# A transformer layer of FFN, windowed attention and FFN on eight cores: twenty tiles in three stages against eighteen tiles in pairs with every weight resident

## The edit

The kernel is written anew. It works on 18 tiles, two of halo, in nine pairs. All seven weight matrices stay in SBUF in f16 and are loaded once; the second FFN's buffers lie where the Q, K and V weights were. The FFN's keys, K and Q are made feature-major (weights stationary, 256 tokens moving), so that they need no transpose. The products of the first FFN go through all eight PSUM banks in turn. Attention runs in slots, eight to a pair of tiles; a slot makes some of the projections, the scores of one group of four heads of a query tile (queries on the partitions, the window's 384 keys along the row, 32 features to a matmul, four heads on four row groups), and the value product of the group three slots earlier. VectorE adds the mask and takes each row's maximum, ScalarE takes the exponential, the DMA transposes the probabilities (1,536 columns at a time), and a column of ones beside V gives the sum. Rope and the LayerNorm's power of -0.5 move to GpSimd, the sigmoid becomes a tanh, and LayerNorm's sums come from VectorE's statistics instruction. The first two pairs of the second FFN are worked in the last slots of attention. The x, ln2, transposes and stores are all issued from the SyncE queue.

```diff
-NH, HD, DM = 16, 64, 1024
-NT = 20
...
+NH, DM = 16, 1024
+NT = 18
...
+def b_units(p, s):
+    if p <= LAST:
+        if s in (0, 2, 6, 7):
+            kind, u = ("K", s) if s < 4 else ("Q", 2 * (s - 6))
+            return [(kind, p, u), (kind, p, u + 1)]
+        if s in (3, 4):
+            return [("V", p, s - 3, 0), ("V", p, s - 3, 1)]
+    elif s in (0, 2):
+        return [("kc", p - 8, s), ("kc", p - 8, s + 1)]
+    elif s in (3, 4):
+        return [("rc", p - 8, s - 3, 0), ("rc", p - 8, s - 3, 1)]
+    elif s in (6, 7):
+        return [("vc", p - 8, s - 6, 0), ("vc", p - 8, s - 6, 1)]
+    r = 2 * p - 5 if s == 1 else 2 * p - 4
+    return [("W", r, 0), ("W", r, 1)] if 1 <= r <= 17 else []
+def group(p, s):
+    n = 8 * p + s - 16
+    return (n // 4 + 1, n % 4) if 0 <= n < 68 else None
...
+    xp = [at(f"xp{i}", [128, DM], F32, U0 + 4 * K * i) for i in range(2)]
+    kT = at("kT", [128, 8, 7 * 128], F16, U0 + 8 * K)
+    vaug = at("vaug", [128, 7, NH * 65], F16, U0 + 22528)
...
+    P = [at(f"P{i}", [128, 4 * 384], F16, U0 + 66048 + 3 * K * i) for i in range(2)]
+    PT = [at(f"PT{i}", [128, 12, 128], F16, U0 + 72192 + 3 * K * i) for i in range(3)]
...
+        def probs_t(r, g):
+            n = 4 * (r - 1) + g
+            y.wait_ge(*emptied(("S", r, g, 3)))
+            if n >= 3:
+                y.wait_ge(*full(("O", (n - 3) // 4 + 1, (n - 3) % 4)))
+            elif n == 0:
+                y.wait_ge(S["bo"], 17)
+                for i in range(2):
+                    y.wait_ge(S[f"sl2{i}"], 16 * 9)
+            y.dma_start(PT[n % 3][:, :, :], P[n % 2][:, :], transpose=True).then_inc(S[f"pt{n % 3}"], 16)
...
+        def evac_qk(key):
+            kind, p, u = key
+            i = 8 * p + u + (4 if kind == "Q" else 0)
+            lo = 128 if (kind == "Q" and p == 0) else 0
+            a.wait_ge(*full(key))
+            if i >= 4:
+                a.wait_ge(S["rope"], i - 3)
+            for b in range(2):
+                c = u + 4 * b + (8 if kind == "K" else 0)
+                last = a.activation(raw[i % 4][:, b, lo:256], bank(key)[:, 256 * b + lo:256 * (b + 1)], AF.Identity,
+                                    bias=qkb[:, c:c + 1], scale=1.0 if kind == "K" else 0.125)
+            last.then_inc(evac_sem(key), 1)
...
+        def exps(r, g):
+            n = 4 * (r - 1) + g
+            if n >= 2:
+                a.wait_ge(S[f"pt{(n - 2) % 3}"], 16 * ((n - 2) // 3 + 1))
+            elif n == 0:
+                a.wait_ge(*emptied(("va", 8, 1, 1)))
+                for i in range(2):
+                    a.wait_ge(*transposed("a", 16 + i))
+            for j in range(4):
+                i = 4 * (n % 2) + j
+                a.wait_ge(S["rowmax"], 2 * n + j // 2 + 1)
+                a.activation(P[n % 2][:, 384 * j:384 * (j + 1)], pb[j][:, 0:384], AF.Exp,
+                             bias=nmx[:, i:i + 1]).then_inc(S[f"ev{j}"], 1)
...
+        def mix_k(st, p):
+            B = bufs[st]
+            lf, xr, xk = B["ln_fm"][p % 2], B["xr"][p % 2], B["xk"][p % 2]
+            if pidx(st, p) >= 2:
+                v.wait_ge(*full(("k" + st, p - 2, 3)))
+            for c in range(8):
+                last = v.tensor_scalar(xk[:, c, :], xr[:, c, :], mu[:, 8 + c:9 + c], None, ALU.mult)
+            step(last)
+            v.wait_ge(S["dve"], own[0])
+            v.tensor_tensor(xk[:, :, :], xk[:, :, :], lf[:, :, 16:272], ALU.add).then_inc(S[f"mixk_{st}"], 1)
...
+        def gate(st, p, t, h):
+            key = ("v" + st, p, t, h)
+            x = x_at(st, 2 * p + t)[:, 512 * h:512 * (h + 1)]
+            v.wait_ge(*full(key))
+            v.wait_ge(*emptied(("r" + st, p, t, h)))
+            step(v.scalar_tensor_tensor(bank(key)[:, :], bufs[st]["r_sb"][p % 2][:, t, 512 * h:512 * (h + 1)], 1.0,
+                                        bank(key)[:, :], ALU.add, ALU.mult))
+            v.wait_ge(S["dve"], own[0])
+            v.tensor_tensor(x, bank(key)[:, :], x, ALU.add).then_inc(evac_sem(key), 1)
...
+        def maxima(r, g):
+            n = 4 * (r - 1) + g
+            kind = 1 if r == 2 else (2 if r == 17 else 0)
+            edges = AP(psum, 0, [[4096, 128], [512, 4], [256, 2], [1, 128]])
+            for j in range(4):
+                v.wait_ge(*full(("S", r, g, j)))
+            step(v.tensor_tensor(edges, edges, AP(mask, 384 * kind, [[1152, 128], [0, 4], [256, 2], [1, 128]]),
+                                 ALU.add))
+            v.wait_ge(S["dve"], own[0])
+            for b in range(2):
+                v.tensor_reduce(nmx[:, 4 * (n % 2) + 2 * b:4 * (n % 2) + 2 * b + 2],
+                                AP(psum, 1024 * b, [[4096, 128], [512, 2], [1, 384]]), AX.X, ALU.max,
+                                negate=True).then_inc(S["rowmax"], 1)
+
+        def normalise(r, g):
+            key = ("O", r, g)
+            v.wait_ge(*full(key))
+            if g == 0 and r >= 3:
+                v.wait_ge(S[f"atf{r % 2}"], 16 * ((r - 1) // 2))
+            step(v.reciprocal(rz[:, :], AP(psum, 2048 + 64, [[4096, 128], [65, 4]])))
+            v.wait_ge(S["dve"], own[0])
+            v.tensor_tensor(attn_tm[r % 2][:, 256 * g:256 * (g + 1)].rearrange("p (h d) -> p h d", d=64),
+                            AP(psum, 2048, [[4096, 128], [65, 4], [1, 64]]),
+                            AP(rz, 0, [[4, 128], [1, 4], [0, 64]]), ALU.mult).then_inc(S["ev4"], 1)
...
+        def open_bank(key):
+            b, n = FILL[key]
+            if n:
+                t.wait_ge(S[f"ev{b}"], n)
+            return pb[b]
+
+        def keys(st, p, u):
+            key = ("k" + st, p, u)
+            if u == 0:
+                t.wait_ge(S[f"mixk_{st}"], pidx(st, p) + 1)
+            if st == "a" and p == 0:
+                t.wait_ge(S[f"gwk{u}"], 16)
+            ps = open_bank(key)
+            for j in range(2):
+                for c in range(8):
+                    last = t.matmul(ps[:, 256 * j:256 * (j + 1)], wk[:, c, 128 * (2 * u + j):128 * (2 * u + j + 1)],
+                                    bufs[st]["xk"][p % 2][:, c, :], start=(c == 0), stop=(c == 7))
+            last.then_inc(S[f"full{FILL[key][0]}"], 1)
...
+        def scores(r, g):
+            sl = [kslot(r - 1), kslot(r), kslot(r + 1 if r < 17 else 1)]
+            segs = [[0, 1]]
+            for i in (1, 2):
+                if sl[i] == sl[i - 1] + 1:
+                    segs[-1][1] += 1
                 else:
+                    segs.append([i, 1])
+            t.wait_ge(S["rope"], 8 * (r // 2) + g + 5)
+            if r < 17:
+                t.wait_ge(S["rope"], 8 * ((r + 1) // 2) + g + 1)
+            for j in range(4):
+                open_bank(("S", r, g, j))
+            for si, (i0, n) in enumerate(segs):
+                for b in range(2):
+                    for j in range(4):
+                        q = qT[32 * j:32 * j + 32, g + 4 * b, 128 * (r % 4):128 * (r % 4) + 128]
+                        k = kT[32 * j:32 * j + 32, g + 4 * b, 128 * sl[i0]:128 * (sl[i0] + n)]
+                        last = t.matmul(pb[j][:, 128 * i0:128 * (i0 + n)], q, k, start=(b == 0), stop=(b == 1))
+                        if b == 1 and si == len(segs) - 1:
+                            last.then_inc(S[f"full{j}"], 1)
+        def weighted(r, g):
+            n = 4 * (r - 1) + g
+            key = ("O", r, g)
+            t.wait_ge(S[f"pt{n % 3}"], 16 * (n // 3 + 1))
+            if n == 0:
+                t.wait_ge(S["vones"], 1)
+            nb = [r - 1, r, r + 1 if r < 17 else 1]
+            if g == 0:
+                for q in nb:
+                    t.wait_ge(*emptied(("V", q // 2, q % 2, 1)))
+            ps = open_bank(key)
+            for j in range(4):
+                for i, q in enumerate(nb):
+                    last = t.matmul(ps[:, 65 * j:65 * (j + 1)], PT[n % 3][:, 3 * j + i, :],
+                                    vaug[:, kslot(q), 65 * (4 * g + j):65 * (4 * g + j + 1)],
+                                    start=(i == 0), stop=(i == 2))
+            last.then_inc(S["full4"], 1)
+        def ffn_pair(st, p):
+            for u in range(4):
+                keys(st, p, u)
+            if st == "c" and p == 3:
+                out_proj(("W", 17, 0))
+                out_proj(("W", 17, 1))
+            for i in range(2):
+                for h in range(2):
+                    recept(st, p, i, h)
+            if st == "a" and p == 2:
+                bias_product(0)
+                bias_product(1)
+            for i in range(2):
+                for h in range(2):
+                    values(st, p, i, h)
+
+        for p in range(2):
+            for u in range(4):
+                keys("a", p, u)
+        for unit in (recept, values):
+            for p in range(2):
+                for i in range(2):
+                    for h in range(2):
+                        unit("a", p, i, h)
+        for p in range(2, LAST + 1):
+            ffn_pair("a", p)
+
+        for p in range(11):
+            for s in range(8):
```

(152 more changed lines are left out.)

1418 lines of the change are left out of this document (707 added, 711 removed).

## The computation

```python
def layernorm(x): return (x - mean(x)) / sqrt(var(x) + 1e-5)
def ffn(x):                                   # x: [4, 4096, 1024]
    x_prev = shift_right_by_one_token(x)      # zero at the start
    xr = mu_r * x + (1 - mu_r) * x_prev
    xk = mu_k * x + (1 - mu_k) * x_prev
    r = sigmoid(xr @ W_r.T)
    k = square(relu(xk @ W_k.T))
    return r * (k @ W_v.T)
def attn(x):                                  # 16 heads of 64
    q, k, v = split(x @ Wqkv + bqkv)          # rope on q and k, table of 256 positions
    scores = q @ k.T / 8 + mask               # only keys within 128 tokens either way
    return softmax(scores) @ v @ Wo + bo
x = x + 0.5 * ffn(layernorm(x))
x = x + attn(layernorm(x))
x = x + 0.5 * ffn(layernorm(x))
```

## Where the time went without the edit

| | before |
|---|---|
| measured, median of 3 runs | 1625.1 us (1621.17 to 1627.14) |
| profiled execution, its span | 1621.0 us (cores 1600.3 to 1621.0) |
| TensorE busy | 957.8 us (59%), 4645 matmuls |
| VectorE busy | 610.9 us (38%) |
| ScalarE busy | 495.6 us (31%) |
| GpSimd busy | 38.4 us (2%) |
| moved by DMA | 141.04 MB, mean 87 GB/s |
| mean granted TensorE clock | 0.769 of full speed |

### Profiler output for the unedited kernel

The page is one execution under the profiler, slowest core; times in us unless marked ns, Lnnn a source line. Parts: engine busy times, 40 slices in busy tenths (PEclk is TensorE's granted clock), DMA queues, the critical chain, the costliest instruction groups (busy, mean ns, idle before and its releaser), DMA issues.

```text
span 1621.0 us, 16992 instructions; the slowest of 8 cores (1600.3 to 1621.0 us)
## 1 busy us (share of the span) xinstructions
PE 957.8 (59%) x4645; PEld 413.6 (26%) x4645; DVE 610.9 (38%) x1674; ACT 495.6 (31%) x1054; POOL 38.4 (2%) x71
## 2 busy tenths in 40 slices
PE   0067505677715545773467777676676744777566
PEld 0022202233301222332233333333333321323222
DVE  1065404444421133333133334444444425444552
ACT  0133202324212223432233333333334323342231
POOL 1000000000010000000000000000000010000000
PEclk9999757788866866775677777777777767888878
DMA  9913593432273131269421222222222382333222
GB/s 152 209 33 101 96 116 84 105 92 70 72 249 94 33 57 23 57 92 125 90 59 52 65 66 66 66 65 53 53 53 53 83 262 52 91 95 88 65 72 72
DMA packets 224363, 141.04 MB, mean 87 GB/s; under 512 B 195472, under 2 KB 197648, under 8 KB 224080
## 3 DMA queue, kind: packets, MB, share of 16 engines
q1 hardware_dynamic: 193088, 48.25, 16.5%
q0 software_dynamic: 16592, 50.08, 15.6%
q10 hardware_dynamic: 14592, 41.63, 7.4%
HBM read 86.47 MB, written 39.85 MB: 78 GB/s over the span
## 4 chain that ended last, share of the span: by engine, by line
PE 33%; DVE 24%; DMA 15%; issue 9%; ACT 8%; SPq 4%; another core or an unknown queue 4%; ACTq 2%; DVEq 1%; POOL 0%; POOLq 0%
PE pb L811 15%; PE pb L780 6%; DMA ln_fm_s<-ln_tm 5%; DMA ln2fm_s<-ln_tm 4%; PE pb L829 4%; PE pb L844 4%; DVE xkm_s L557 3%; DVE xrm_s L554 3%; DMA kfm_s<-kpre_s 3%; PE pb L762 3%; DVE attn_tm_s L713 2%; PE pb L813 2%; ACT qsq L319 2%; DVE ln_tm L530 2%
## 5 line engine op out<-in xcount | busy, mean ns | idle before, releaser
L811 PE MATMUL pb<-warena,ln2fm_s 128*128 128x512 f16 x912 | 242.9, 414 | 161.3 <-DMA ln2fm_s<-ln_tm 161.3
L780 PE MATMUL pb<-warena,kfm_s 128*128 128x512 f16 x560 | 155.1, 440 | 178.6 <-DMA kfm_s<-kpre_s 178.6
L762 PE MATMUL pb<-warena,xrm_s 128*128 128x512 f16 x560 | 137.5, 402 | 123.6 <-DVE xkm_s L557 98.3
L667 DVE TENSOR_REDUCE qm_s<-qsq 128x16 f32<-128x1024 f16 x19 | 23.2, 1220 | 396.6 <-ACT qsq L466 396.6
L829 PE MATMUL pb<-qpl_s,kpl_s 65*128 65x128 f16 x816 | 124.4, 290 | 67.6 <-ACT probsT_s L482 65.3
L811 PEld LDWEIGHTS pb<-warena,ln2fm_s 128*128 128x128 f16 x912 | 85.3, 103 | 287.5 <-issue 219.1
L482 ACT ACTIVATE probsT_s<-pb 128x384 bf16<-128x384 f32 x272 | 131.1, 490 | 38.3 <-PE pb L829 31.2
L844 PE MATMUL pb<-vaug_s,probsT_s 128*128 128x65 f16 x816 | 89.9, 235 | 81.5 <-DVE probsT_s L694 69.1
L315 ACT ACTIVATE ln_tm<-xr_sb 128x1024 f16<-128x1024 f32 x56 | 58.9, 1052 | 238.8 <-issue 118.2
L780 PEld LDWEIGHTS pb<-warena,kfm_s 128*128 128x128 f16 x560 | 60.3, 110 | 270.5 <-issue 225.0
L762 PE MATMUL pb<-warena,xkm_s 128*128 128x512 f16 x560 | 126.6, 379 | 0.0
(11 more groups left out here) (84 smaller groups left out, 844.9 us busy)
## 6 DMA issues: line engine op xcount, KB each, us to landing
xr_sb<-xscr POOLq DMA_DIRECT2D x36, 512.0 KB, 4.5
xr_sb<-x ACTq DMA_DIRECT2D x20, 512.0 KB, 5.0
xscr<-xr_sb ACTq DMA_DIRECT2D x19, 512.0 KB, 2.8
xscr<-xr_sb POOLq DMA_DIRECT2D x17, 512.0 KB, 2.9
out<-xr_sb ACTq DMA_DIRECT2D x16, 512.0 KB, 2.7
wqkv<-wqkv POOLq DMA_DIRECT2D x1, 6144.0 KB, 60.2
warena<-wqkv ACTq DMA_DIRECT2D x3, 2048.0 KB, 30.6
warena<-ffn ACTq DMA_DIRECT2D x3, 2048.0 KB, 20.2
```

What stands on the lines that cost most here:

```text
L762: last = t.matmul(pb[q][:, :], xm[:, g % 2, c, 128 * ti:128 * (ti + 1)], warena[:, c, woff + 512 * js:woff + 512 * (js + 1)], start=(c == ...
L780: last = t.matmul(pb[4 + js][:, :], F["kfm"][:, pp, c, :], warena[:, c, 2 * DM + 512 * js:2 * DM + 512 * (js + 1)], start=(c == 0), stop=( ...
L811: t.matmul(pb[bk][:, :], ln2fm[:, j % 2, c, :], warena[:, c, 512 * js:512 * (js + 1)], start=(c == 0), stop=False)
```

## On the chip

The kernel now needs 44.2% less time.

The kernel after takes 907.3 us, the median of four runs (904.93 to 908.14), against 1625.0 us for the kernel before: a ratio of 0.558, 95% interval 0.557 to 0.560, or 718 us less. The prediction was 1,095 us with a range of 990 to 1,230 us. In some executions the cores of one die read a lower granted clock and the time is some per cent longer; every time and ratio of a run here is taken from the executions without that.

What follows compares the result with a forecast made beforehand. The prediction took the kernel before to be bound by waits; for the new one, first FFN 276 us, attention 660 us, last six pairs 144 us and tail 15 us made 1,095 us, range 990 to 1,230 us.

Steps and rivals of the forecast that it cites:

- Bound by waits, not by one engine: Kernel before: TensorE idles at every hand-over; busy 269 of 535 us in first FFN, 469 of 695 us in attention.
- First FFN 276 us: First FFN of the new kernel: 60 us of loading, then nine pairs at 24 us each, 216 us.
- last six pairs 159 us: End of the second FFN: six pairs at 24 us, 144 us, and 15 us of tail.
- VectorE near its limit: First FFN: VectorE has about 22 us of work for a pair, so a pair was put at 24 us.
- Attention 660 us: Attention stage of the new kernel: 88 slots at about 7.5 us each, 660 us.
- 88 slots of 7.5 us: Each attention slot: large matmuls 3.3 us, value products 1.3 us, score matmuls 1.3 us; about 7.5 us with the clock between levels.
- eight score matmuls 1.3 us: In an attention slot: eight matmuls of 384 columns, each three quarters of 0.208 us, 1.3 us.
- twelve value products 1.3 us: In an attention slot: twelve value products at 0.11 us each, a price from the kernel before, 1.3 us.
- a clock between its levels: In attention: TensorE's granted clock was expected between its levels, making a slot about 7.5 us.
- ScalarE and VectorE hide: In an attention slot: ScalarE's 4 x 0.49 us of exponentials and two evacuations, and VectorE's about 4 us, both hide.
- the strongest way to a slower kernel: Scores-to-exponentials chain in one four-bank set: 14 us a slot with mixed-in FFN at clock 0.50, kernel 1,665 us; slower 0.05.

## Looking back

### Why the prediction was right in direction and wrong in size

**The main cause of the measured outcome.** The change gives 718 us mainly because TensorE no longer waits at hand-overs: its idle time falls from 663 to 186 us, which is two thirds of the gain, while its busy time falls from 958 to 719 us. Three runs that put waits into the new kernel, with every instruction kept, show what such waits cost. With the projections of attention in two clumps for a pair of tiles in place of one piece in nearly every slot the kernel took 1022.3 us (+115 us); with the value product one slot behind its scores in place of three, 1045.4 us (+138 us); with the FFN's mix of the next pair behind the gates of this one, 971.6 us (+64 us). And the old kernel without its conversions and refills of weights took 1521.3 us (-103 us). These four are not a sum: the two of attention act on the same slots, and the lag of the value product has no counterpart in the old kernel. The 477 us of idle time are the traces' number; no run takes all of it apart. The last third of the gain is busy time in attention, read from the traces and not isolated by a run: one tile less of Q, K and V, no bias products (62 us busy before, 4 us after), scores 124 to 36 us, value products 90 to 37 us, and a clock of 0.94 in place of 0.71.

**"Bound by waits, not by one engine": right.** In the first FFN TensorE is busy for 224.6 us before and 223.6 us after, in 491 and 294 us. The work hardly changed there (18 tiles in place of 19); the idle time did.

**First FFN 276 us, last six pairs 159 us: near, in part by luck.** Measured 294 and 139 us. In the first FFN 60 us of loading and 216 us for nine pairs had been counted. TensorE's first matmul came at 34.5 us, and the nine pairs took 260 us, with waits of 8.6 and 18.3 us among the first of them; the two errors offset one another. The forecast of VectorE near its limit, 22 us of work in a pair of 24 us, was right for a later pair: 22.6 us in 25.7 us. In the last FFN a pair has 15.1 us of VectorE's work, TensorE has no gap between most pairs, and a pair takes 20.8 us.

**Attention 660 us, from 88 slots of 7.5 us: this is the step that failed.** It took 472 us, 188 us less, which is the whole error (the other two stages, +18 and -20 us, cancel). The first sixteen slots hold no scores and took 52 us together, 3.3 us each, where 7.5 us had been counted for each of them: 68 us too many. In the other 72, 420 us stand against 540 us forecast, and a full slot takes 5.32 us. Its terms, forecast and measured: projections 3.3 and 3.6 us; eight score matmuls 1.3 us and twelve value products 1.3 us, together 2.6 us, against 0.44 + 0.37 us; a factor of about 1.27 for a clock between its levels, which is 1.6 us, against none, since the clock is 1.00 in the steady slots; and a wait of nothing against 0.7 to 0.9 us. The value products were priced at 0.11 us each, from a kernel that ran most of them at half clock in groups of three, where a group's busy time of 0.33 us runs on past the start of the next scores, which can come 0.13 us after the group's own; and the factor for the clock was put on top of that price. The score matmuls were priced by their columns, one after the other. With four heads on four row groups the eight overlap and are through after 0.44 us.

The Trainium skill, "TensorEngine Tiling (Array Packing)", section "Theoretical Speedup", gives up to 4x where a dimension is 32 or less. The trace agrees in kind: 0.44 us in place of 1.25 us, the eight one after the other, is 2.8x.

**"ScalarE and VectorE hide": half right.** They hide in busy time, but not in latency. A slot has 0.7 to 0.9 us in which TensorE waits for the exponentials, because there is one set of four score banks and scores, mask, maximum, exponentials and the next scores go round in a ring of 5.3 us: each waits for the one before. Without the mask's 1.23 us the kernel took 847.1 us (-60 us) and the slot 4.4 us. That is the ring that the prediction named as the strongest way to a slower kernel. It was there, but at 5.3 us and not at 14 us.

**The clock follows the waits, and then adds to them.** In the new kernel it falls with the waits: 0.99 in the steady slots, 0.83 with the value product one slot behind, 0.78 with clumped projections; and after such a wait 32 projection matmuls take 5.77 us in place of 3.66 us. So the +115, +138 and +64 us hold the waits and the lower clock together. A higher clock by itself was not shown to be worth anything in the old kernel: with idle-time matmuls added in front of the heads its attention ran at 0.79 in place of 0.72 and its time stayed at 1621.3 us, but most of the heads' own matmuls still ran at half clock.

**What stays open.** Why the score matmuls overlap as well in either order: head by head, with two neighbours on one row group, the kernel took 904.3 us and the eight of a slot 0.52 us, the same as with the four heads in turn. So that the four row groups are what makes them overlap was not shown either. How much of the busy time saved in attention is the clock and how much the form of the matmuls was not separated.

### What to carry to other kernels

Spread the large matmuls over the softmax, one piece to each group of heads, and put the product that needs a transpose so many slots behind that the transpose has landed (three here; two were not tried). The same instructions in clumps, or with a lag of one slot, cost 115 and 138 us on top of 907 us. Price a new order with the ring through each single buffer, not with busy sums: one VectorE operation of 1.23 us in the ring was worth 60 us, while TensorE, VectorE and the DMA rings all had room. And do not take the price of a small matmul from a stage that ran it at half clock, nor put a factor for the clock on such a price once more.

### What the runs showed of the hardware

- While a DMA converted 6 MB from memory to memory, two transposes landed after 56.3 us, a 512 KB load after 55.7 us and a store after 48.1 us. In the run without the conversions the same three took 3.1, 4.1 and 2.9 us.
- In the first FFN of the kernel after, four of the eight cores (2, 3, 6, 7) read a granted clock of 0.81 in each stretch of 10 us read between 130 and 210 us, with 40 matmuls of 512 columns in 10 us where full clock gives 48. Cores 0, 1, 4 and 5 read 1.00 in most of those stretches, and got through no more: 393 matmuls on core 0 in these 80 us against 399 on core 6, with 68.1 against 79.3 us busy. The spans of all eight differ by 1%. In the other three executions lower mean clocks stood in neighbouring cores too: 0.92 in cores 2 and 3, 0.89 in 4 and 5, 0.88 in 0 and 1, with 0.93 to 0.95 in the rest. The rows of that view of the kernel after, for core 6, the slowest, and for core 0:

```profile
130.00:140.00 10.00, 10.00 (x40) 4.16 (x39) 7.37 (x23) 4.60 (x7) 1.28 (x4) 0.81 0.20 39
130.00:140.00 10.00, 10.00 (x64) 6.06 (x63) 8.71 (x22) 3.08 (x5) 0.49 (x1) 1.00 0.00 0
```

- On GpSimd a product or sum of 512 f16 values per partition takes 1.15 to 1.19 us and the power of -0.5 on one value per partition 0.58 us; 353 us of work on GpSimd went on beside the rest, and it has 8% of the chain that ended last.
